# Splitting the edge sums and reordering three engines' hand-written turns in the last stage of a graph network kernel

## Chip, cores, metric

One NeuronCore of a Trainium2 chip runs the whole program. The metric is the device time of one launch in microseconds (us); the median of three runs stands for a kernel.

## What is computed

The reference is two layers of a graph network on 6250 nodes with 256 features and 100000 directed edges, sorted by their target node. Each layer adds a graph part, a mixing part and an expert part to its input. The part that matters here is layer 1, from which the last stage of the kernel comes:

```python
alpha = leaky_relu(a_src[src] + a_dst[dst], 0.2)        # 4 heads; self loops added
amax = segment_max(alpha, dst)
ex = exp(alpha - amax[dst])
agg = segment_sum(xp[src] * (ex / segment_sum(ex, dst)[dst])[..., None], dst)
gat = elu(agg + bias)                                   # graph attention
fx = mix(xn)             # projections, linear attention per node, hyperbolic maps
x = x + gat + fx
x = x + shared_mlp(ln(x)) + top2_of_4_experts(ln(x))
```

## The kernel before

The kernel is written by hand for the engines: every wait is a semaphore wait that stands in the code, and nothing reorders the instructions. It runs in stages; the one that is changed is the last, `layer1_outputs`, which takes some 1750 of the 4177 us. It works on 49 tiles of 128 nodes. The edges of a tile are padded to 18 steps of 128 edges (`STEPS = 18`, `HALF = 9`).

What is done to one tile is cut into some twenty parts for each engine, and three strings, `DVE_ORDER`, `ACT_ORDER` and `PE_ORDER`, give the order of the parts within a turn. `name@late` means that in turn u the part `name` is done for tile u - late. So a tile's work is spread over about five turns, and an engine works on several tiles within a turn. Of turn u:

- **VectorE (DVE)** does, in this order: `build` (L1986, the 128 x 2304 mask of tile u: which edge belongs to which node), `exponents` of tile u-1, `finish` of u-2 (L2055 to L2066; waits until that tile's edge sums are done), `scan` of u (L1994), `norm` of u-3 (L2092), `tangent` (L2071), `scale` of u-1 (L2050, two instructions that multiply the gathered rows by their edge weight), `last_of_run`, `gate_1`, `sum_up`, `gate_2`, `node_max`, `gate_3` (its last instruction is L2135), `weigh` of u-3 (L2139, L2141), `attend` of u (L2097 to L2106) and `outputs` of u-3 (L2147). Then `build` of the next tile follows.
- **ScalarE (ACT)** starts a turn with `expand` of tile u-1 (L1850, widens the mask to float32 for the sums; waits for the sums of the tile before, since there is one buffer), then `rows` of u (L1854, copies what `scan` reads), `exps` of u-1 (L1874 to L1877), `st0` and the rest. It ends with `square3`, `copies0`, `mixed_turned`, `copies1` and `square2` (L1903, the norm of the next tile).
- **TensorE (PE)** does `scores` of u (L2182), `residual` (L2248), `turn_run` (L2196), `st0` (L2190), `turned` of u-3 (L2255, waits for `norm`), `st1`, `layer_1` of u-3 (L2263 to L2271), `st2`, `pick` (L2202), `sums` of u-1 (L2219, 36 matmul records: 18 steps in two records each), `layer_2` of u-3 (L2277, L2279), `lift0` of u+1 (L2227, L2229), `fetch` of u (L2210), `turn_weighed` (L2285, L2288) and `outputs` (L2292 to L2297) of u-3, `turn_mixed` of u (L2240), `lift1`.
- **GpSimd (POOL)** has no order string. It gathers the source rows of the edges, one indirect DMA for each step (L1820), and computes inverse roots for the three other engines (L1829 to L1834):

```python
def gather(t, steps):
    if t >= 3:
        pool.wait_ge(s["agg_done"], t - 2)
    for j in steps:
        pool.indirect_dma_start(messages[:, t % 3, j, :], ...)
for turn in range(T + 3):
    if turn + 1 < T:
        gather(turn + 1, range(EARLY))          # EARLY = 5
    roots(turn)       # waits for square2 of this tile; norm and tangent wait for it
    if turn + 1 < T:
        gather(turn + 1, range(EARLY, STEPS))
```

`messages` has three buffers, so the gathers of tile u+2 write where tile u-1 stood and must wait for the sums of tile u-1, of which `agg_done` tells. The numbering of POOL's loop is by one ahead of what is seen in time: its five early gathers of tile u+2 fall at the end of turn u, just before the roots with which turn u+1 goes on. The semaphore `roots_ready` is raised behind L1834.

The program's listing of what the diff touches:

Of the kernel before, what the change touches and what calls it, by code (L numbers as in the profile page):

```python
# [55 lines left out]
EARLY = 5  # L56
DVE_ORDER = ("build@0 exponents@1 finish@2 scan@0 norm@3 tangent@1 scale@1 last_of_run@0 gate_1@3 sum_up@2 gate_2@3 "
             "node_max@0 gate_3@3 weigh@3 attend@0 outputs@3")
ACT_ORDER = ("expand@1 rows@0 exps@1 st0@0 elu@2 xf_turned@3 st1@0 scale@0 square4@1 tanh@2 layer_1@3 st2@0 gates@3 picks@0 relu@-1 "
             "ratios@3 layer_2@3 fetches@0 weights@3 hx_turned@3 square3@0 copies0@-1 mixed_turned@0 copies1@-1 square2@-1")  # L60
PE_ORDER = ("scores@0 residual@1 turn_run@0 st0@0 turned@3 st1@0 layer_1@3 st2@0 pick@0 sums@1 layer_2@3 "
            "lift0@-1 fetch@0 turn_weighed@3 outputs@3 turn_mixed@0 lift1@-1")


class Ctx:
# [1609 lines left out]
def layer1_outputs(nc, g):  # L1675


    with ExitStack() as ctx:
# [60 lines left out]
        s = {n: sem("e_" + n) for n in names}  # L1739
# [12 lines left out]
        def turns(parts, order):  # L1752

            steps = [item.split("@") for item in order.split()]
            for turn in range(-1, T + 4):
                for name, late in steps:
                    t = turn - int(late)
                    if 0 <= t < T:
                        parts[name](t)
# [86 lines left out]
        def _(act):  # L1846
# [111 lines left out]
            def hx_turned(t):  # L1958
# [7 lines left out]
                   "square4": square4, "tanh": tanh, "xf_turned": xf_turned, "layer_1": layer_1, "gates": gates, "ratios": ratios,  # L1966
                   "layer_2": layer_2, "weights": weights, "hx_turned": hx_turned}, ACT_ORDER)

# [209 lines left out]
        def _(pe):  # L2178
# [6 lines left out]
            def turn_spread(r):  # L2185
                def part(t):
                    pe.wait_ge(s["spread_ready"], t + 1)
                    pe.wait_ge(s["st_copied"], t * 3 + r)
                    for j in range(6):
                        last = pe.transpose(st_ps[:, j * P:(j + 1) * P], spread_h[:, t % 2, r * 6 + j, :], ident_h[:, :])  # L2190
                    last.then_inc(s["st_done"], 1)
                return part
# [17 lines left out]
                    last = pe.matmul(fetch_ps[:, j * 24:(j + 1) * 24], spread_t[:, j, :], node_h[:, :, :].rearrange("p k n -> p (k n)"), start=True, stop=True)  # L2210
                last.then_inc(s["fetched_done"], 1)

            def sums(t):
                pe.wait_ge(s["agg_ready"], t)
                pe.wait_ge(s["expanded"], t + 1)
                for half in range(2):
                    pe.wait_ge(s["scaled"], t * 2 + half + 1)
                    for j in range(half * HALF, half * HALF + HALF):
                        last = pe.matmul(agg_ps[:, 0:D + 4], spread[:, j, :], messages[:, t % 3, j, 0:D + 4], start=j == 0, stop=j == STEPS - 1)  # L2219
                last.then_inc(s["agg_done"], 1)  # L2220

            def lift(r):
                def part(t):
                    pe.wait_ge(s["h_in"], t + 1)
                    pe.wait_ge(s["m_copied"], t * 2 + r)
                    for c in range(3):
                        pe.transpose(m_ps[0][:, c * P:(c + 1) * P], conv_in[:, t % 2, r * 3 + c, :], g.ident[:, :])  # L2227
                    for c in range(3):
                        last = pe.matmul(m_ps[1][:, c * P:(c + 1) * P], conv_in[:, t % 2, r * 3 + c, :], w_pw[:, r * 3 + c, :], start=True, stop=True)  # L2229
                    last.then_inc(s["m_done"], 1)  # L2230
                return part
# [59 lines left out]
            def outputs(t):  # L2291
# [4 lines left out]
                for c in range(2):  # L2296
                    last = pe.matmul(f_ps[1][:, 0:D], hid_x2t[:, c, :], x_w3[:, c, :], start=False, stop=c == 1)  # L2297
                last.then_inc(s["expert_done"], 1)
            pe.wait_ge(s["weights"], LOADS)
            turns({"scores": scores, "st0": turn_spread(0), "st1": turn_spread(1), "st2": turn_spread(2), "turn_run": turn_run, "pick": pick, "fetch": fetch,  # L2300
                   "sums": sums, "lift0": lift(0), "lift1": lift(1), "turn_mixed": turn_mixed, "residual": residual, "turned": turned, "layer_1": layer_1, "layer_2": layer_2,
                   "turn_weighed": turn_weighed, "outputs": outputs}, PE_ORDER)


# [100 lines left out]
```

## Time and profile before

| | |
|---|---|
| median of three runs | 4182.02 us (4179.39 to 4182.55) |
| the profiled execution, whole | 4179.22 us |
| its span, first to last instruction | 4177.5 us |
| busy over the span: PE, DVE, ACT, POOL | 77%, 60%, 42%, 55% |
| granted TensorE clock, mean of the span | 0.862 |
| last stage, 2530 to 4046 us: PE, DVE, ACT, POOL busy | 1216.0, 1174.2, 841.9, 995.7 us of 1516 |

Times in the rows are microseconds from the start of the span. The last stage is very regular: each turn repeats the same pattern of about 35 us on every engine. One turn, from 3271.2 to 3306.1 us, is therefore shown as the model of all; it is called the model turn.

### The profile page before, as it was taken

Reading aid. Unit: us, or ns where it says so; the run is one execution under the profiler, and the core shown is the slowest. Engines: PE = TensorE matmul, PEld = TensorE weight load, DVE = VectorE, ACT = ScalarE, POOL = GpSimd, SP = SyncE. Lnnn points to the kernel's source line nnn. Section 1 sums busy time; section 2 is a strip of 40 time slices with the busy share of each in tenths; the row PEclk is TensorE's granted clock in tenths of the full one; section 3 lists DMA queues with packets and bytes.
Section 4 is the critical chain, followed back from the end, with each engine's and each line's share of the span. In section 5 each row is a group of like instructions: output and inputs, shape, how many; then the busy total and the mean of one; then the engine's idle time right before and its main releaser. Section 6 shows DMA issues by size and latency. Waiting matters only on the chain. (4 is left out here: it accounts for less than half of the span.)

```text
span 4177.5 us, 60280 instructions
## 1 busy us (share of the span) xinstructions
PE 3227.6 (77%) x18623; PEld 2783.2 (67%) x18623; DVE 2509.4 (60%) x6851; ACT 1762.4 (42%) x4710; POOL 2294.1 (55%) x2269
## 2 busy tenths in 40 slices
PE   0269978988989778999468558888878778888787
PEld 0147767877878667888457546666766666676665
DVE  6445455666656552000576467777777777777775
ACT  0025534444444232333123255555555555555553
POOL 2167777777777402222440276666666666666660
PEclk9989999999999859999789767777787887778877
DMA  4153344444444315766344533333333333333330
GB/s 137 43 186 101 107 120 130 128 126 127 127 129 133 81 60 198 234 235 227 112 143 130 156 93 94 94 95 95 95 92 92 94 95 93 94 93 93 93 89 12
DMA packets 320776, 488.38 MB, mean 117 GB/s; under 512 B 55601, under 2 KB 242188, under 8 KB 320460
## 3 DMA queue, kind: packets, MB, share of 16 engines
q0 software_dynamic: 94752, 264.28, 22.8%
q1 hardware_dynamic: 225707, 220.27, 16.6%
q8 instruction: 151, 2.47, 0.3%
q14 instruction: 166, 1.35, 0.1%
HBM read 398.73 MB, written 85.63 MB: 116 GB/s over the span
## 5 line engine op out<-in xcount | busy, mean ns | idle before, releaser
L1820 POOL DMA_INDIRECT e_messages<-att_table,e_src x882 | 1039.8, 1179 | 293.1 <-issue 293.1
L761 POOL DMA_INDIRECT b_messages<-sup_table,e_src x882 | 890.0, 1009 | 275.2 <-issue 268.7
L962 PE MATMUL b_agg<-b_messages,b_spread 128*128 128x256 f32 x1764 | 430.2, 394 | 84.0 <-DMA b_messages<-sup_table,e_src 84.0
L962 PEld LDWEIGHTS b_agg<-b_messages,b_spread 128*128 128x128 f32 x1764 | 334.1, 197 | 135.1 <-issue 89.5
L2219 PE MATMUL e_aggps<-e_messages,e_spread 128*128 128x260 f32 x1764 | 402.9, 388 | 0.0
L2219 PEld LDWEIGHTS e_aggps<-e_messages,e_spread 128*128 128x128 f32 x1764 | 334.7, 192 | 49.4
L1330 POOL DMA_INDIRECT d_rows<-xe_table,slot_token x112 | 105.8, 945 | 409.5 <-PE d_turn L1370 259.7
L772 ACT ACTIVATE b_spread<-b_mask,e_weight 128x128 f32<-128x128 bf16 x882 | 267.4, 392 | 125.5 <-PE b_agg L962 123.7
L1359 DVE TENSOR_TENSOR d_y<-d_down,d_w 128x512 f32<-128x512 f32 x56 | 38.8, 692 | 387.4 <-PE d_down L1391 387.4
L2050 DVE TENSOR_TENSOR e_messages<-e_messages 128x2304 f32<-128x2304 f32 x98 | 247.7, 2566 | 0.0
L1391 PE MATMUL d_down<-d_w,d_hidden 128*128 128x256 f32 x896 | 202.5, 379 | 0.0
L1041 PEld LDWEIGHTS b_q<-b_h1t,b_w 128*128 128x128 f32 x1568 | 196.7, 204 | 3.7
L806 ACT ACTIVATE b_hidden<-b_q,b_b 128x128 f32<-128x128 f32 x392 | 111.8, 368 | 203.8 <-PE b_q L1041 203.8
L1041 PE MATMUL b_q<-b_h1t,b_w 128*128 128x128 f32 x1568 | 195.6, 286 | 0.0
L1023 PE MATMUL b_down<-b_w,b_hidden 128*128 128x256 f32 x784 | 182.3, 386 | 1.6 <-ACT b_hidden L806 1.6
L1391 PEld LDWEIGHTS d_down<-d_w,d_hidden 128*128 128x128 f32 x896 | 166.2, 190 | 20.2
L2240 PE MATMUL e_f<-ident,e_mixed 128*128 128x128 f32 x196 | 53.2, 425 | 154.6 <-DVE e_mixed L2106 154.6
L2097 DVE RECIPROCAL e_divisor<-e_divisor 128x512 f32<-128x512 f32 x49 | 164.0, 3346 | 0.4
L1023 PEld LDWEIGHTS b_down<-b_w,b_hidden 128*128 128x128 f32 x784 | 145.1, 190 | 25.0 <-ACT b_hidden L806 2.2
L1829 POOL TENSOR_SCALAR e_bounded<-e_rootin 128x4 f32<-128x4 f32 x52 | 16.8, 324 | 259.9 <-ACT e_squares L1903 207.8
L2271 PE MATMUL e_f<-e_xft,e_xw 128*128 128x128 f32 x784 | 153.5, 379 | 0.0
L1655 PEld LDWEIGHTS c_conv<-c_pairt,c_wconv 128*128 128x128 f32 x1176 | 150.2, 204 | 4.6
(442 smaller groups left out, 7513.3 us busy)
## 6 DMA issues: line engine op xcount, KB each, us to landing
d_w<-L_ffn_down SPq DMA_DIRECT2D x56, 640.0 KB, 5.1
d_w<-L_ffn_up SPq DMA_DIRECT2D x56, 514.0 KB, 4.0
conv<-c_conv SPq DMA_DIRECT2D x49, 384.0 KB, 2.8
e_conv<-conv SPq DMA_DIRECT2D x49, 384.0 KB, 3.6
y_table<-d_y SPq DMA_DIRECT2D x56, 256.0 KB, 2.2
b_messages<-sup_table,e_src POOLq DMA_INDIRECT x882, 2.8
e_messages<-att_table,e_src POOLq DMA_INDIRECT x882
att_table<-c_table SPq DMA_DIRECT2D x49, 134.0 KB, 2.0
```

The costliest lines, as they stand in the source:

```text
L761: pool.indirect_dma_start(messages[:, q % MSG, j, :], None, g.sup_table[:, :], bass.IndirectOffsetOnAxis(ap=g.e_src[:, e:e + 1], axis=0)). ...
L772: last = act.activation(spread[:, q % SPR, j, :], mask[:, q % MSK, j, :], ACT.Copy, scale=g.e_weight[:, e:e + 1])
L962: last = pe.matmul(agg_ps[t % 2][:, 0:D], spread[:, q % SPR, c % HALF, :], messages[:, q % MSG, c % HALF, :], start=j == 0, stop=j == STEP ...
L1023: pe.matmul(down_ps[:, 0:D], hidden[:, o, :], w_2[:, o, :], start=o == 0, stop=False)
L1041: last = pe.matmul(up_ps[u][:, (o % 4) * P:(o % 4 + 1) * P], w_1[:, c, o * P:(o + 1) * P], h1_t[:, c, :], start=c == 0, stop=c == 1)
L1391: last = pe.matmul(down_ps[i % 2][:, r * D:(r + 1) * D], hidden[:, i % 2, c, r * P:(r + 1) * P], w_2[:, i % WB, c * D:(c + 1) * D], start= ...
L1655: last = pe.matmul(out, w_conv[:, c, o * P:(o + 1) * P], pair_t[:, b, 2 + c, :], start=c == 0, stop=c == 1)
L1820: pool.indirect_dma_start(messages[:, t % 3, j, :], None, g.att_table[:, :], bass.IndirectOffsetOnAxis(ap=g.e_src[:, t * STEPS + j:t * STE ...
L2050: dve.tensor_tensor(features, features, messages[:, t % 3, part, D:D + 4].unsqueeze(3).broadcast_to([P, HALF, 4, 64]), ALU.mult).then_inc( ...
L2097: dve.reciprocal(divisor[:, :, :], divisor[:, :, :])
L2219: last = pe.matmul(agg_ps[:, 0:D + 4], spread[:, j, :], messages[:, t % 3, j, 0:D + 4], start=j == 0, stop=j == STEPS - 1)
L2271: last = pe.matmul(f_ps[0][:, e * P:(e + 1) * P], x_w1[:, e, c, :], xf_t[:, c, :], start=c == 0, stop=c == 1)
```

## The change

Nothing that is computed changes, and no instruction is added or taken out. In the last stage,

- ACT does `rows` and `exps` ahead of `expand`;
- PE does `st0` ahead of `turn_run`;
- PE's `sums` is cut into `sums0` (steps 0 to 8) in the old place and `sums1` (steps 9 to 17) behind `outputs`, ahead of `turn_mixed`; the accumulation stays in its own PSUM bank meanwhile. `agg_done` is raised at the end of `sums1`.

```diff
-ACT_ORDER = ("expand@1 rows@0 exps@1 st0@0 elu@2 xf_turned@3 st1@0 ...
+ACT_ORDER = ("rows@0 exps@1 expand@1 st0@0 elu@2 xf_turned@3 st1@0 ...
-PE_ORDER = ("scores@0 residual@1 turn_run@0 st0@0 turned@3 st1@0 layer_1@3 st2@0 pick@0 sums@1 layer_2@3 "
-            "lift0@-1 fetch@0 turn_weighed@3 outputs@3 turn_mixed@0 lift1@-1")
+PE_ORDER = ("scores@0 residual@1 st0@0 turn_run@0 turned@3 st1@0 layer_1@3 st2@0 pick@0 sums0@1 layer_2@3 "
+            "lift0@-1 fetch@0 turn_weighed@3 outputs@3 sums1@1 turn_mixed@0 lift1@-1")
...
-            def sums(t):
-                pe.wait_ge(s["agg_ready"], t)
-                pe.wait_ge(s["expanded"], t + 1)
-                for half in range(2):
+            def sums(half):
+                def part(t):
+                    pe.wait_ge(s["agg_ready"], t)
+                    pe.wait_ge(s["expanded"], t + 1)
                     pe.wait_ge(s["scaled"], t * 2 + half + 1)
                     for j in range(half * HALF, half * HALF + HALF):
                         last = pe.matmul(agg_ps[:, 0:D + 4], spread[:, j, :], messages[:, t % 3, j, 0:D + 4], start=j == 0, stop=j == STEPS - 1)
-                last.then_inc(s["agg_done"], 1)
+                    if half:
+                        last.then_inc(s["agg_done"], 1)
+                return part
```

## Rows read from the trace of the kernel before

**Rows 1.** Who waited for whom, 2530 to 4046 us: total, times, longest
```profile
POOL e_bounded L1829 <- ACT e_squares L1903: 185.8, 43, 6.7
DVE e_hidx L2139 <- PE e_f L2279: 57.3, 43, 2.0
```

**Rows 2.** DVE in the model turn, in order of time: start, duration, instruction
```profile
3277.88 0.41 DVE L2092 TENSOR_SCALAR e_xf<-e_xrows,e_mv,e_root 128x256 f32<-128x256 f32 x1 [1.13 <-POOLq L1835]
...
3294.61 0.16 DVE L2135 TENSOR_TENSOR e_weightx<-e_weightx,e_second 128x4 f32<-128x4 f32 x1
3295.45 0.42 DVE L2139 TENSOR_TENSOR e_hidx<-e_f,e_xb 128x256 f32<-128x256 f32 x1 [0.68 <-PE e_f L2279]
3295.95 0.42 DVE L2141 SCALAR_TENSOR_TENSOR e_hidx<-e_hidx,e_weightx 128x256 f32<-128x256 f32 x1
...
3302.80 2.55 DVE L1986 TENSOR_TENSOR e_spreadh<-node,e_dst 128x2304 bf16<-128x2304 f32 x1
```

**Rows 3.** ACT at the start of the model turn
```profile
3273.93 2.10 ACT L1850 CAST e_spread<-e_spreadh 128x2304 f32<-128x2304 bf16 x1
3275.93 0.36 ACT L1854 COPY e_rowst<-e_rowps 72x256 f32<-72x256 f32 x1
```

**Rows 4.** POOL in the model turn, roots first, last early gather last
```profile
3274.12 0.34 POOL L1829 TENSOR_SCALAR e_bounded<-e_rootin 128x4 f32<-128x4 f32 x1 [5.68 <-ACT e_squares L1903]
...
3297.49 0.95 POOL L1820 DMA_INDIRECT e_messages<-att_table,e_src  x1 [0.30 <-issue]
...
3302.91 3.26 POOL L1820 DMA_INDIRECT e_messages<-att_table,e_src  x1 [0.30 <-issue]
```

**Rows 5.** PE in the model turn
```profile
3276.80 0.38 PE L2196 MATMUL e_rowps<-ident,e_run 72*128 72x72 f32 x1 [2.41 <-DVE e_run L1994]
...
3285.99 8.14 PE L2219 MATMUL e_aggps<-e_messages,e_spread 128*128 128x260 f32 x36
...
3302.60 1.12 PE L2240 MATMUL e_f<-ident,e_mixed 128*128 128x128 f32 x4 [3.24 <-DVE e_mixed L2106]
```

**Rows 6.** DVE, the first `norm` and the one 44 turns later
```profile
2501.16 0.41 DVE L2092 TENSOR_SCALAR e_xf<-e_xrows,e_mv,e_root 128x256 f32<-128x256 f32 x1 [4.13 <-POOLq L1835]
...
4053.30 0.41 DVE L2092 TENSOR_SCALAR e_xf<-e_xrows,e_mv,e_root 128x256 f32<-128x256 f32 x1 [1.13 <-POOLq L1835]
```

**Rows 7.** POOL in two early turns, last early gathers and the roots behind them
```profile
2464.03 0.24 POOL L1829 TENSOR_SCALAR e_bounded<-e_rootin 128x4 f32<-128x4 f32 x1
2466.70 1.04 POOL L1831 TENSOR_TENSOR e_root<-e_bounded,e_exponent 128x4 f32<-128x4 f32 x1 [2.43 <-issue]
...
2489.13 2.16 POOL L1820 DMA_INDIRECT e_messages<-att_table,e_src  x1 [0.30 <-issue]
...
2495.35 0.95 POOL L1820 DMA_INDIRECT e_messages<-att_table,e_src  x1 [0.30 <-issue]
2496.37 0.24 POOL L1829 TENSOR_SCALAR e_bounded<-e_rootin 128x4 f32<-128x4 f32 x1
2499.38 1.04 POOL L1831 TENSOR_TENSOR e_root<-e_bounded,e_exponent 128x4 f32<-128x4 f32 x1 [2.76 <-issue]
```

**Rows 8.** DVE in the later of these turns, the mask of a tile
```profile
2487.92 2.55 DVE L1986 TENSOR_TENSOR e_spreadh<-node,e_dst 128x2304 bf16<-128x2304 f32 x1
```

**Rows 9.** PE in a turn in which it waits for `weigh`
```profile
4133.89 0.44 PE L2288 MATMUL e_f<-ident,e_hidx 128*128 128x128 f32 x2 [0.29 <-DVE e_hidx L2141]
...
4135.31 1.13 PE L2297 MATMUL e_f<-e_xw,e_hidx2t 128*128 128x256 f32 x4
```

**Rows 10.** Stretches of the model turn: length, PE busy (instructions), granted clock, DMA
```profile
3274.40:3276.80 2.40, 0.00 (x0) 1.00 0.26 88
...
3299.40:3302.60 3.20, 0.00 (x0) 0.70 0.37 107
3302.60:3306.10 3.50, 3.02 (x13) 0.50 0.26 77
```

**Rows 11.** PE, the first edge sums of the stage
```profile
2443.73 9.92 PE L2219 MATMUL e_aggps<-e_messages,e_spread 128*128 128x260 f32 x36
```

More of the change, by code:

```diff
@@ L58 @@
              "node_max@0 gate_3@3 weigh@3 attend@0 outputs@3")
-ACT_ORDER = ("expand@1 rows@0 exps@1 st0@0 elu@2 xf_turned@3 st1@0 scale@0 square4@1 tanh@2 layer_1@3 st2@0 gates@3 picks@0 relu@-1 "
+ACT_ORDER = ("rows@0 exps@1 expand@1 st0@0 elu@2 xf_turned@3 st1@0 scale@0 square4@1 tanh@2 layer_1@3 st2@0 gates@3 picks@0 relu@-1 "
              "ratios@3 layer_2@3 fetches@0 weights@3 hx_turned@3 square3@0 copies0@-1 mixed_turned@0 copies1@-1 square2@-1")
-PE_ORDER = ("scores@0 residual@1 turn_run@0 st0@0 turned@3 st1@0 layer_1@3 st2@0 pick@0 sums@1 layer_2@3 "
-            "lift0@-1 fetch@0 turn_weighed@3 outputs@3 turn_mixed@0 lift1@-1")
+PE_ORDER = ("scores@0 residual@1 st0@0 turn_run@0 turned@3 st1@0 layer_1@3 st2@0 pick@0 sums0@1 layer_2@3 "
+            "lift0@-1 fetch@0 turn_weighed@3 outputs@3 sums1@1 turn_mixed@0 lift1@-1")
 class Ctx:
@@ L2300, in _ @@
             turns({"scores": scores, "st0": turn_spread(0), "st1": turn_spread(1), "st2": turn_spread(2), "turn_run": turn_run, "pick": pick, "fetch": fetch,
-                   "sums": sums, "lift0": lift(0), "lift1": lift(1), "turn_mixed": turn_mixed, "residual": residual, "turned": turned, "layer_1": layer_1, "layer_2": layer_2,
+                   "sums0": sums(0), "sums1": sums(1), "lift0": lift(0), "lift1": lift(1), "turn_mixed": turn_mixed, "residual": residual, "turned": turned, "layer_1": layer_1, "layer_2": layer_2,
                    "turn_weighed": turn_weighed, "outputs": outputs}, PE_ORDER)
```

## The prediction

> **What bounds the kernel now.** I read the page first for where the time is, then the waits of the last stage, then one turn of it engine by engine, and last its first turns, where POOL is what the others wait for. The reader is to see that the 35 us turn closes over DVE, and that POOL's slack is small against what the change does to it.
>
> The turn repeats. `norm` stands at 2501.16 and, 44 turns later, at 4053.30 [rows 6]: 1552.14 / 44 = 35.28 us a turn. In the model turn the chain runs so: ACT's `square2` ends and POOL's roots start at 3274.12, having waited 5.68 us for it [rows 4]; `norm` starts at 3277.88 [rows 2]; DVE is then busy almost without a pause up to L2135, which ends at 3294.77; it waits 0.68 us for PE's `layer_2` [rows 2]; `weigh` ends at 3296.37, then `attend`, then `outputs` and `build` at 3302.80. `attend` releases PE, ACT and the next `square2`, and so the next roots. Over the stage POOL waits for `square2` 185.8 / 43 = 4.3 us a turn, and DVE waits in front of L2139 57.3 / 43 = 1.33 us a turn [rows 1]. That last wait is what can be won: `layer_2` is queued behind all 36 matmuls of the edge sums (8.14 us from 3285.99) [rows 5].
>
> **The change, part by part.**
>
> 1. `rows` and `exps` ahead of `expand`. The 2.0 us of L1850 no longer stand in front of `rows` [rows 3], so `scan` comes 2 us earlier. It buys nothing on DVE: the next thing in its queue is `norm`, which already waits 1.13 us for the roots [rows 2]; that wait becomes 3.1 us. `expand` itself ends about 1 us later, at some 3277, and is needed at 3285.99. `st0` ahead of `turn_run` fills PE's 2.41 us pause [rows 5] with no more than 0.85 us of work that is off the chain. I take 0 for all of it; if ACT's copies came earlier by all of that, the ends would be -0.4 and 0 us a turn, and only while DVE does not decide.
>
> 2. `sums0` in the old place, `layer_2` behind it. Half of 8.14 us is 4.07, so `layer_2` comes 4 us earlier: the sums end at 3294.13 and L2139 starts at 3295.45 now, 1.3 us for `layer_2`, so 3290.06 + 1.3 = 3291.4, ahead of L2135's end. `weigh` then starts at 3294.85 and ends at 3294.85 + 0.42 + 0.08 + 0.42 = 3295.77 in place of 3296.37. This is 0.60 us in the model turn, more in the turns where PE's clock is late. With nothing else the turn would be DVE's alone: 35.28 falls to about 34.33 (the model turn's 34.93, 3271.20 to 3306.13, less 0.60).
>
> 3. `sums1` behind `outputs`. When PE waits for `weigh`, its last output matmul ends 4135.31 + 1.13 - (4133.89 - 0.06) = 2.61 us after it [rows 9]. So `outputs` ends at 3298.38 and `sums1`, 4.15 us from the overlapped start at 3298.24, at 3302.39. On PE it fills a pause (`turn_mixed` waits 3.24 us there [rows 5]). But `agg_done` now comes at 3302.4 instead of 3294.1. Who waits for it: `expand` and `finish`, both in the next turn, and POOL's five early gathers, which stand in POOL's queue **ahead of the roots**. Before, the first of them started at 3297.49 [rows 4], some 3 us after the sums; now it can't start before about 3302.5. Behind them wait the roots, and behind these `norm`, `tangent`, ACT's `scale` and all of the turn.
>
> 4. What five gathers and the roots cost at that place. `build` starts 6.43 us behind `weigh` (3302.80 - 3296.37 [rows 2]), so at 3302.20, and ends at 3304.75. The first gather starts inside it, and a gather that does so ends 0.82 us after the mask: in the model turn it takes 3.26 us and ends at 3306.17, with the mask ending at 3305.35 [rows 2, 4]; in the early turn 2491.29 against 2490.47 [rows 7, 8]. The other four run at 0.95 + 0.30 = 1.25 us each. This very sequence (a gather held by the mask, four more, then roots with no pause) stands in the early turn: mask ends 2490.47, last gather ends 2496.30, L1829 at 2496.37, `norm` at 2501.16 [rows 6, 7, 8]. That is 10.69 us from the mask's end to `norm`. The roots are slow there: 4.79 us from L1829 to `norm` against 3.76 in the model turn [rows 2, 4], since L1831 starts 3.01 us behind L1829; one turn earlier it was 2.67 [rows 7]. So 10.35 to 10.69; I take 10.69, the turn that has a `norm` and a full DVE as the later ones do.
>
> **Sum.** `norm` at 3304.75 + 10.69 = 3315.44 less 3277.88: a turn of 37.56 us, or 37.22 by the lower end. With rounding I take 37.5. Each of the 44 intervals of [rows 6] has early gathers: 44 x (37.50 - 35.28) = +98 us. In the turns behind, with no gathers left, the gain of part 2 stays: 1.6 and 0.6 us and some more, about -3. So +95 us on the profiled execution's own 4179.2 us (span 4177.5 and 1.7 around it): 4274. The median of the runs lies 2.8 us above that execution; I put the forecast at **4275 us**, 2.2% slower.
>
> The hold by the mask is the dearest term, 2.1 us a turn: with it the last gather ends at 3304.75 + 5.83 = 3310.6, without it at 3302.5 + 5 x 0.95 + 4 x 0.30 = 3308.4. The Trainium skill (SBUF — State Buffer, "SBUF: two separate sides") has a rule that speaks against putting gathers there: a DMA whose descriptors GpSimd writes is starved while VectorE holds the pair of ports that the two share, and goes on right after. It names perf-mode copies for this; whether a broadcasting compare counts is settled by the 3.26 us row, not by the page. Read narrowly (no such copy, no hold) the sum would be the fourth rival's; by the rule as the trace shows it, it is mine.
>
> **The rivals.**
>
> - *One gather slips in ahead of the mask.* `sums1` ends only 0.2 us after `build` starts in my sum. If PE is 0.4 us faster there, one gather is over before the mask, and the hold takes the second: 1.25 us less, 44 x 1.25 = 55, 4220 us. For: the thin margin. Against: PE's part is taken from a turn at full clock, and can hardly be faster.
> - *PE at half clock when `sums1` comes.* The clock was granted in full until a pause of 2.40 us and one of 3.20 us, and was 0.50 behind them [rows 10]; the first sums of the stage, after a long pause, took 9.92 us instead of 8.14 [rows 11]. In the new order PE waits for `fetch`'s input, for `gate_3` and for `weigh`, each for less than 1 us, but close together. At half speed `sums1` takes 4.1 us more and the matmuls of `outputs` some 1.6 (of the 2.61, the rest is ACT's), so they end at 3308.1; five gathers with nothing to hold them take 5.95, so the last ends 3314.2 instead of 3310.6: +3.6 us a turn, 4275 + 158 = 4433. If a third of the turns have it, 4328. Up to 1 us of PE's lateness costs nothing, since the mask holds the gather anyway. Against: the pauses that brought the clock down were far longer.
> - *Faster.* If the gathers' wait is absorbed (because POOL has 4.3 us of slack on average, and 5.68 in the model turn), what stays is part 2: 44 x (34.33 - 35.28) = -42, with the tail -45: 4137 us. It decides if five gathers end before the next `square2`, near 3308.4: they would have to be released by 3302.4 and find neither mask nor slow roots. They are released just then, but the mask alone puts them at 3310.6.
> - *No change.* The release is late, but the mask does not hold the gather (it is another gather that writes, or the order is the other way): last gather 3302.5 + 5.95 = 3308.4, `norm` 4.86 later at 3313.3: 35.4 us a turn, with the tail some +3: 4185 us. Against: every gather that started within a mask in the rows was held.
>
> **Chances and range.** My sequence 0.65 (own range 4255 to 4295: turns of 37.1 to 38.0 us); a gather ahead of the mask 0.07; half clock in a part of the turns 0.13; faster 0.07; no change 0.05; something else, slower, 0.03. What can be told from no change is about 0.2%, 8 us. So slower 0.88, same 0.05, faster 0.07. The range 4220 to 4340 holds the first two and half clock in up to 40% of the turns.
>
> **What would show it.** Right: POOL's wait for ACT in front of L1829 gone, with a wait of some 5 us in front of the first early gather in its place; in each turn a gather of about 3.1 us at the mask; L1831 some 3 us behind L1829; DVE's wait in front of `norm` at 4 us or more; no wait left in front of L2139; PE's sums in two groups of 18 and no pause ahead of `turn_mixed`; a turn of 37.5 us. Wrong: POOL still waiting for `square2` and turns under 35 us (the faster rival), `sums1` near 8 us (half clock), or the early gathers all of 0.95 us. The forecast hangs most on the time at which `sums1` ends against `build`, and on the slow roots.

## The result and the profile after

The changed kernel takes 4272.85 us in the median of three runs (4262.30 to 4274.89) against 4182.02 us: 1.0214 times as long, 95% interval 1.0196 to 1.0232. The forecast was 4275 us. The profiled execution took 4274.89 us, its span 4273.1 us.

Who waited for whom in the last stage after the change, 2530 to 4150 us (total, times, longest), the answer to [rows 1]:

```profile
POOL e_messages L1820 <- PE e_aggps L2219: 308.8, 44, 8.4
...
DVE e_xf L2092 <- POOLq L1835: 267.2, 43, 6.9
```

Before, POOL waited for ACT's `square2` in front of the roots, 4.3 us a turn, and DVE for `layer_2` in front of L2139, 1.33 us a turn. Both rows are gone. In their place POOL waits 308.8 / 44 = 7.0 us a turn for the edge sums in front of its first early gather, and DVE 6.2 us for the roots in front of `norm`. The chain that ended last says the same for the whole program: it was PE's for 19% of the span and POOL's for 6%,

```profile
PE 19%; issue 7%; POOL 6%; DVE 4%; ACT 2%; DVEq 2%; POOLq 1%; ACTq 1%
```

and now it is:

```profile
POOL 18%; issue 15%; DVE 6%; POOLq 3%; DVEq 2%; PE 1%; ACT 0%; ACTq 0%
```

The turn, by `norm` as in [rows 6]:

```profile
2505.36 0.41 DVE L2092 TENSOR_SCALAR e_xf<-e_xrows,e_mv,e_root 128x256 f32<-128x256 f32 x1 [5.47 <-POOLq L1835]
...
4154.38 0.41 DVE L2092 TENSOR_SCALAR e_xf<-e_xrows,e_mv,e_root 128x256 f32<-128x256 f32 x1 [6.23 <-POOLq L1835]
```

1649.02 / 44 = 37.48 us, against 35.28 before: +97 us over the 44 turns. What lies ahead of them is 4.2 us longer (over all kernels of this document, whose earlier stages are the same, the first `norm` stands between 2498.4 and 2505.4) and what lies behind them 5.5 us shorter: +95.6 us of span.

The turns come in two kinds. POOL in one of the first kind, which begins with `norm` at 3478.55; it answers to [rows 4, 7]:

```profile
3496.73 0.95 POOL L1820 DMA_INDIRECT e_messages<-att_table,e_src  x1 [0.30 <-issue]
3502.39 2.97 POOL L1820 DMA_INDIRECT e_messages<-att_table,e_src  x1 [4.71 <-PE e_aggps L2219]
3505.66 0.94 POOL L1820 DMA_INDIRECT e_messages<-att_table,e_src  x1 [0.30 <-issue]
...
3509.60 0.95 POOL L1820 DMA_INDIRECT e_messages<-att_table,e_src  x1 [0.30 <-issue]
3510.62 0.24 POOL L1829 TENSOR_SCALAR e_bounded<-e_rootin 128x4 f32<-128x4 f32 x1
3513.32 1.05 POOL L1831 TENSOR_TENSOR e_root<-e_bounded,e_exponent 128x4 f32<-128x4 f32 x1 [2.46 <-issue]
```

This is the forecast sequence: the last of the 13 later gathers ends, POOL waits, the first early gather is held by the mask, four more follow, then the roots with no pause. DVE in the same turn, the end of `gate_3`, `weigh` and `build`:

```profile
3494.56 0.16 DVE L2135 TENSOR_TENSOR e_weightx<-e_weightx,e_second 128x4 f32<-128x4 f32 x1
3494.64 0.42 DVE L2139 TENSOR_TENSOR e_hidx<-e_f,e_xb 128x256 f32<-128x256 f32 x1
3495.13 0.43 DVE L2141 SCALAR_TENSOR_TENSOR e_hidx<-e_hidx,e_weightx 128x256 f32<-128x256 f32 x1
...
3501.98 2.55 DVE L1986 TENSOR_TENSOR e_spreadh<-node,e_dst 128x2304 bf16<-128x2304 f32 x1
```

No wait is left in front of L2139, the mask starts 6.42 us after `weigh`, and the held gather ends at 3505.36, 0.83 us after the mask. `norm` follows at 3515.11: a turn of 36.56 us. PE in this turn, its waits for `gate_3` and for `weigh`:

```profile
3494.87 0.27 PE L2287 MATMUL e_f<-ident,e_weightx 128*5 128x128 f32 x1 [0.99 <-DVE e_weightx L2135]
3495.61 0.44 PE L2290 MATMUL e_f<-ident,e_hidx 128*128 128x128 f32 x2 [0.48 <-DVE e_hidx L2141]
```

The turn after it is of the second kind. PE there, from the same two waits on, and POOL's first and last early gathers:

```profile
3531.43 0.27 PE L2287 MATMUL e_f<-ident,e_weightx 128*5 128x128 f32 x1 [0.99 <-DVE e_weightx L2135]
3532.17 0.44 PE L2290 MATMUL e_f<-ident,e_hidx 128*128 128x128 f32 x2 [0.48 <-DVE e_hidx L2141]
...
3534.35 2.08 PE L2299 MATMUL e_f<-e_xw,e_hidx2t 128*128 128x256 f32 x4
3536.22 5.74 PE L2219 MATMUL e_aggps<-e_messages,e_spread 128*128 128x260 f32 x18
```

```profile
3542.23 0.94 POOL L1820 DMA_INDIRECT e_messages<-att_table,e_src  x1 [7.99 <-PE e_aggps L2219]
...
3547.41 0.95 POOL L1820 DMA_INDIRECT e_messages<-att_table,e_src  x1 [0.30 <-issue]
```

The clock tells the two apart; the same stretch of PE's work, from `weigh` to the end of `sums1`, in the first and in the second turn (length, busy, granted clock, DMA):

```profile
3495.70:3502.20 6.50, 6.50 (x31) 1.00 0.23 65
3532.60:3542.00 9.40, 9.40 (x29) 0.64 0.18 54
```

At half clock for a part of it (1.2 of 2.4 GHz), `sums1` ends 3.3 us later, after the mask; so no gather is held, and the turn is 37.75 us. PE's two waits are the same in both turns, 0.99 and 0.48 us, and the granted clock is 1.00 through them in both; only in the second does it fall behind them.

Taking each of the 44 turns by the length of its `sums1`, 13 have it at full clock throughout (4.1 us) and 31 do not (4.7 to 5.8 us). The 13 take 36.87 us in the mean (36.45 to 37.52), the 31 take 37.73 us (36.56 to 38.41). The two turns shown lie 1.2 us apart, the means 0.87 us. The kinds overlap, because in both some turns have their `gate_3` up to 0.8 us later than others, and because in 5 of the 31 the first early gather still starts in the last part of the mask.

### The profile page after: what moved, and what is told of

It reads as the page before. It is cut to its first block and busy times, and to the rows that moved or that the text cites. A ratio compares the mean times of both kernels' runs of the same rounds, so it can differ in the third digit from the quotient of the medians.

```text
span 4273.1 us, 60329 instructions
## 1 busy us (share of the span) xinstructions
PE 3199.6 (75%) x18623; PEld 2752.9 (64%) x18623; DVE 2504.5 (59%) x6851; ACT 1770.6 (41%) x4710; POOL 2247.7 (53%) x2269
## 5 line engine op out<-in xcount | busy, mean ns | idle before, releaser
L1820 POOL DMA_INDIRECT e_messages<-att_table,e_src x882 | 995.0, 1128 | 588.6 <-PE e_aggps L2219 308.8
L2219 PE MATMUL e_aggps<-e_messages,e_spread 128*128 128x260 f32 x1764 | 446.8, 412 | 0.0
L2219 PEld LDWEIGHTS e_aggps<-e_messages,e_spread 128*128 128x128 f32 x1764 | 364.1, 209 | 63.9
L2257 PE MATMUL e_f<-ident,e_xf 128*128 128x128 f32 x98 | 33.0, 439 | 289.7 <-DVE e_xf L2092 289.7
L2257 PEld LDWEIGHTS e_f<-ident,e_xf 128*128 128x128 f32 x98 | 14.0, 200 | 297.5 <-DVE e_xf L2092 297.4
L2092 DVE TENSOR_SCALAR e_xf<-e_xrows,e_mv,e_root 128x256 f32<-128x256 f32 x49 | 20.2, 413 | 280.6 <-POOLq L1835 280.6
L2097 DVE RECIPROCAL e_divisor<-e_divisor 128x512 f32<-128x512 f32 x49 | 164.0, 3346 | 0.4
```

The lines of the kernel that those rows point to most:

```text
L1820: pool.indirect_dma_start(messages[:, t % 3, j, :], None, g.att_table[:, :], bass.IndirectOffsetOnAxis(ap=g.e_src[:, t * STEPS + j:t * STE ...
L2097: dve.reciprocal(divisor[:, :, :], divisor[:, :, :])
```

## The experiments

All were timed in five rounds beside the kernel before on the same chip. Ratios are to the kernel before, with the 95% interval; "turn" is the mean of the same 44 intervals. The experiments stand in three sets, in which the kernel before took 4180.73 us (1, 2, 3, 7), 4182.45 us (4, 5, 8, 9) and 4177.9 us (6, 10); across the sets, ratios are compared, not times.

**1. The reorderings alone**

```diff
-ACT_ORDER = ("expand@1 rows@0 exps@1 st0@0 ...
+ACT_ORDER = ("rows@0 exps@1 expand@1 st0@0 ...
-... residual@1 turn_run@0 st0@0 ...
+... residual@1 st0@0 turn_run@0 ...          # sums in one piece, old place
```

> The kernel before with ACT's new order and st0 ahead of turn_run, the sums in one piece in their old place. My theory (the whole loss is the later agg_done in front of POOL's early gathers and roots): these two edits lie beside DVE's wait for the roots, so no change, 4174 to 4186 us. Rival (the reordering of ACT or PE itself moves the turn): outside that, up to 0.35 us a turn faster (-16 us) or, if ACT's later expand or PE's later turn_run is missed, slower by 0.3 us a turn (+13 us). To be seen: scan about 2 us earlier, DVE's wait in front of norm at some 3 us in place of 1.1.

4168.93 us, 0.9975 (0.9966 to 0.9984), turn 35.07 us. The wait moved as expected, but there is a small gain, 0.25%, where I had said none:

```profile
DVE e_xf L2092 <- POOLq L1835: 131.2, 42, 3.4
```

131.2 / 42 = 3.1 us in front of `norm`, as worked out. The short turns are 34.9 us in both kernels; the long ones of 35.9 us and more are gone (the longest here is 35.6), and the granted clock of the span is 0.874 in place of 0.862. This fits PE keeping its clock longer, with `st0` and an earlier `turn_run` in its pause; which of the two does it was not tried.

**2. The split alone** (the changed kernel with the two lines of experiment 1 taken back)

> The changed kernel with the old order of ACT and the old place of st0: the split alone. My theory: all of the loss is here, 4262 to 4285 us, turns of about 37.5 us. Rival (the reorderings carry a part of the loss): clearly under 4260 us.

4273.95 us, 1.0221 (1.0207 to 1.0235), turn 37.54 us. The whole loss is in the split.

**3. Two early gathers in place of five, in the changed kernel**

```diff
-EARLY = 5
+EARLY = 2
```

> The changed kernel with two gathers of a tile ahead of the roots in place of five. My theory: three gathers of 1.25 us leave the way to the roots; the two that stay end before the next square2, so POOL waits for square2 again and the turn closes over DVE: 32.5 to 34.3 us a turn, 4055 to 4140 us. A rival in which PE (sums1 late, half clock) or DVE sets the 37.5 us turn whatever POOL does: no change from the changed kernel, 4265 to 4280 us. A rival in which the gathers behind the roots then land too late for the score copy of the next tile: a DMA wait in front of L1989 and more than 4150 us.

4150.91 us, 0.9930 (0.9916 to 0.9944), turn 34.53 us. The loss turns into a gain with PE's and DVE's orders untouched. The median is 11 us above what I had given: POOL waits for `square2` again, but only 51.0 us in 43 turns, and `sums1` is still late, and partly at half clock in 29 of 44 turns. The expectation had another reason for more than 4150 us, gathers that land too late for the score copy; between 2530 and 4000 us no wait of DVE in front of L1989 is seen.

**4. Four early gathers**

```diff
-EARLY = 5
+EARLY = 4
```

> The changed kernel with four early gathers in place of five. If the released gathers in front of the roots are the chain, one gather less is worth its 0.95 + 0.30 us in every turn: 37.48 - 1.25 = 36.2 us a turn, 44 x 1.25 = 55 us, 4218 us (4205 to 4230). If the turn closes elsewhere, no change (4265 to 4280).

4225.89 us, 1.0109 (1.0093 to 1.0124), turn 36.42 us: 47 us for one gather, 1.06 us a turn in place of 1.25. The released gathers are the chain, one by one: L1829 starts 1.22 us earlier behind `norm` in the mean, nearly the whole 1.25. Most of the missing 0.2 us is in the roots, which take 4.65 us in place of 4.49. Only 5 turns of 44 have `sums1` at full clock here, against 13; what that costs was not measured by itself.

**5. Control: two early gathers in the kernel before**

> The kernel before with two early gathers. Control: POOL waits 4.3 us a turn for square2 there, so gathers taken out from in front of the roots must be worth nothing: 4174 to 4186 us, roots at 3.76 us as before. A rival in which EARLY = 2 is better by itself, whatever the sums do: 4150 us or less.

4179.41 us, 0.9995 (0.9986 to 1.0004), turn 35.31 us. Where POOL's wait for `square2` covers them, the three gathers are worth nothing.

**6. A fourth buffer for the gathered rows, in the changed kernel**

```diff
-        messages = sb("e_messages", [P, 3, STEPS, TBL])
+        messages = sb("e_messages", [P, 4, STEPS, TBL])
...
-                if t >= 3:
-                    pool.wait_ge(s["agg_done"], t - 2)
+                if t >= 4:
+                    pool.wait_ge(s["agg_done"], t - 3)
```

(with `t % 4` and a fourth semaphore where the buffers are named)

> The changed kernel, all its orders and EARLY = 5 kept, with a fourth buffer for the gathered rows: the gathers of tile u+2 then wait for the sums of tile u-2, long done, in place of u-1. If the wait on agg_done alone carries the loss, it is gone: POOL waits for square2 again and the split keeps its gain in weigh, 34.0 to 34.6 us a turn, 4120 to 4150 us, although sums1 still ends late and partly at half clock. Rival (the split order is slow on PE or DVE by itself, or the mask's hold and the slow roots are paid whenever the gathers come): 4180 us or more.

4128.19 us, 0.9884 (0.9869 to 0.9899), turn 34.24 us. All orders and the five gathers are as in the changed kernel; only what they wait for is gone. POOL waits for ACT again, 97.7 / 43 = 2.3 us a turn:

```profile
POOL e_bounded L1829 <- ACT e_squares L1903: 97.7, 43, 4.2
```

This is the most direct evidence for the mechanism: between this kernel and the changed one lie 3.3%, some 140 us.

**7. The second half behind `fetch`**

```diff
-... fetch@0 turn_weighed@3 outputs@3 sums1@1 turn_mixed@0 ...
+... fetch@0 sums1@1 turn_weighed@3 outputs@3 turn_mixed@0 ...
```

> The changed kernel with sums1 directly behind fetch, ahead of turn_weighed and outputs: the matmuls of the second half then end near 19.4 us behind norm in place of 23.6 to 26.8, about when POOL's thirteen later gathers end (19.1). My theory: the early gathers are released in time, weigh keeps its gain, 32.5 to 34.3 us a turn, 4055 to 4140 us. Rival (splitting the sums is dear by itself, or outputs now comes too late for DVE): 4180 us or more. If the half clock of sums1 comes from the pauses ahead of weigh, then sums1 is at full clock here in nearly every turn, near 4.2 us.

4127.54 us, 0.9870 (0.9855 to 0.9885), turn 34.22 us. `sums1` takes 4.19 us in all 44 turns. With it PE works through the time in which it had waited for `gate_3`, and `agg_done` comes 19.4 to 20.2 us behind `norm`, in the mean 19.6, some 0.4 us after the 13 later gathers. Three buffers are enough.

**8. The same with two early gathers**

> The kernel with sums1 behind fetch, and two early gathers in place of five. There POOL already waits 1.4 us for square2, but the roots take 4.55 us from L1829 to norm against 3.76 before. If the slow roots come from gathers issued shortly before them, they fall back to 3.8 and the turn from 34.2 to some 33.5 us: 4095 us (4085 to 4110). If not, no change, 4120 to 4132. If the sixteen gathers behind the roots land too late for the next score copy, slower.

4118.44 us, 0.9855 (0.9840 to 0.9870), turn 33.99 us; the roots take 4.36 us from L1829 to `norm` in place of 4.55. The interval overlaps that of experiment 7, so a gain is not shown clear of noise. In the mean the roots did not fall back to 3.76, so this expectation was missed; they did, to 3.79 us in the mean, in the 14 turns in which POOL waited 2 us or more in front of L1829, and not in the other 30 (4.62 us).

**9. PE's pauses filled, in the changed kernel**

```diff
+            def fill(n):
+                for _ in range(n):
+                    pe.transpose(st_ps[:, 6 * P:7 * P], ident_h[:, :], ident_h[:, :])
+
             def turn_weighed(t):
+                fill(8)
                 pe.wait_ge(s["hidden2_ready"], t + 1)
...
+                fill(5)
                 pe.wait_ge(s["hx_ready"], t + 1)
```

> The changed kernel with 8 idle bf16 transposes ahead of turn_weighed's first wait and 5 ahead of its wait for weigh, into an unused part of a PSUM tile (extra work, nothing reads it). In the changed kernel sums1 ran at full clock in 13 of 44 turns (about 36.9 us a turn) and partly at half clock in 31 (about 37.7). Theory A (PE's short pauses ahead of weigh bring the clock down): sums1 near 4.1 us in nearly all turns, the first early gather in the mask, 36.6 to 36.9 us a turn, 4230 to 4250 us. Theory B (the half clock comes from elsewhere, or the fill itself delays outputs): sums1 still 5 to 6 us in most turns and 4265 to 4290 us.

4240.45 us, 1.0143 (1.0127 to 1.0158), turn 36.81 us. Thirteen transposes a turn whose result nothing reads make the kernel 0.7%, some 30 us, faster. `sums1` is at full clock in 43 of 44 turns, and these take 36.80 us in the mean, as the 13 of the changed kernel do (36.87); the sums in the stage, first in this kernel, then in the changed one (mean ns of one record at the end of the busy part):

```profile
L2219 PE MATMUL e_aggps<-e_messages,e_spread 128*128 128x260 f32 x1529 | 353.5, 385 | 0.0
```

```profile
L2219 PE MATMUL e_aggps<-e_messages,e_spread 128*128 128x260 f32 x1558 | 394.2, 411 | 0.0
```

Between the two profiled executions, 38 us apart, 29 us are the 44 turns (0.67 us each) and 9 us what lies behind them.

**10. Four buffers and the filled pauses**

> The kernel with four buffers and the 13 filling transposes as well. If the half clock of sums1 is now what delays turn_mixed and square2, it is some 0.5 us a turn faster than the kernel with four buffers alone, 4095 to 4125 us; if the turn closes over DVE and the roots anyway, the same as it.

4105.27 us, 0.9828 (0.9814 to 0.9841), turn 33.65 us: 0.6 us a turn faster than experiment 6, and the fastest kernel of this study, 1.7% under the kernel before and, by the two ratios, 3.8% under the changed one.

## Why the prediction held, point by point

- **The reorderings are worth 0.** Nearly: 0.25% faster alone (experiment 1). That `norm` swallows the earlier `scan` was right; what an earlier start does to PE's clock I left out.
- **`layer_2` early wins DVE's wait in front of L2139.** Right, and the wait is gone in every turn. I took its size from the model turn, 0.60 us. That turn has one of the smallest waits (0.68 us against a mean of 1.33), because its `gate_3` ends late, 16.89 us behind `norm`: so it does in 21 of 44 turns before the change (16.8 to 17.3), in the other 23 it ends at 16.1 to 16.6. So I had `weigh` end 17.89 us after `norm`, and it was 17.0 at best and 17.29 in the mean. The mean wait stood in [rows 1]; the absolute times should have been taken from several turns.
- **`agg_done` late, five gathers behind it, roots behind them.** Right; shown by experiments 3 to 7, and a gather taken out is worth 1.06 us a turn, near its 1.25 us (4, with 5 as control). The same gathers cost nothing with another buffer or with `sums1` at another place.
- **The mask holds the first gather.** Right where `sums1` ends before the mask does. In the 44 turns after the change 18 gathers start inside a mask, and all 18 end 0.81 to 0.83 us behind it. DVE being busy does not hold a gather by itself: 60 gathers start inside the 3.35 us reciprocal of `attend` (L2097), and each takes 0.94 to 0.95 us. No run took the hold away; its price, 2 us, rests on these rows.
- **The slow roots.** Mis-sized by 0.30 us: 4.49 us in the mean from L1829 to `norm`, not 4.79. I took the higher of two early turns.
- **Full clock at `sums1`.** This is the step that failed. I gave half clock 0.13 and 3.6 us a turn; it came in 31 of 44 turns, which at 3.6 us each would have made 4387 us, and it cost 0.87 us each (37.73 less 36.87, before rounding). It covered only a part of `outputs` and `sums1`, so that `sums1` ended 2.9 us later in the mean and not 5.7, and of these 2 us would have gone to the hold anyway: a gather released after the mask is not held by it.

So the time was met by luck: its errors cancelled. In the full-clock turns I was 0.7 us too high: `weigh` -0.59, one slower gather +0.19, roots -0.32 make 37.56 into 36.84 us, and 36.87 was measured. The 31 others, 0.87 us longer, add 0.61 us to the mean of all, 37.48 us where 37.5 was forecast; 37.5 is close to the mean of two kinds of turn, and not the length of most turns of either. Two smaller errors cancelled as well: the ends of the span were forecast at -3 us and came to +4.2 and -5.5, and the prediction names 2.8 us between the profiled execution and the median but adds only 1 of them (4274 and 2.8 are 4277).

The Trainium skill (SBUF — State Buffer, "SBUF: two separate sides") says that a DMA issued from GpSimd gets no descriptors while VectorE, in a 2-port perf mode, holds the ports that the two share. The trace shows such a hold: the gather that met the mask took 2.97 us, the other four early ones 0.94 to 1.14. But the mask is a comparison of two inputs (TENSOR_TENSOR) and not a copy, as in the Trainium skill's example; which ports it holds, no run here shows.

Of the clock, the trace shows that the same two pauses, 0.99 and 0.48 us, were followed by half clock in one of the two turns shown and not in the other. Experiment 9, which shortened them (to 0.36 and 0.19 us in the turn that begins at 3498.72 us), left `sums1` partly at half clock in 1 turn of 44; in experiments 2, 3, 4 and 6, which left them as they were, it was so in 25 to 39 turns. So the pauses have a part in it, but they do not decide alone, and what tells the two kinds of turn apart is open. The Trainium skill (TensorE: Matmul & The Clock Gate, "Why this matters for your kernels") advises against long pauses between bursts of matmuls; here pauses of 1 us and less already had a part in it.

## What to carry to other kernels

Before a signal is moved later, list everybody who waits for it, and what stands behind that wait in the waiter's queue: here three buffers tied the gathers to the sums, and the gathers stood ahead of the roots that everyone needs. A wait is absorbed only if the slack is larger than the delay plus all the queued work that it pushes along; 4.3 us of slack stood against 5 us of delay, 2 us of hold and a slower root in the full-clock turns, and against 7.9 us of delay and the slower root in the others. If work must fill a pause, prefer a place that raises the signal before anyone asks for it (experiment 7), and then look at the clock that the engine has there.

## What the runs showed that I had not expected

- Work on PE that nothing reads can pay. Thirteen transposes a turn raised the mean granted clock of the profiled execution from 0.863 to 0.885 and took some 30 us off the changed kernel, and 23 us off the one with four buffers.
- The time of POOL's roots goes with how long POOL had waited in front of them. In experiment 6 they took 3.66 us from L1829 to `norm` in all 25 turns with a wait of 2 us or more, and 4.69 to 6.93 us in the 13 with a wait under 1 us; in the changed kernel, where the roots follow the gathers with no pause, 4.35 to 5.36 us. In experiments 3, 7 and 8, with mostly 0 to 2 us between, they varied from turn to turn, with waits of up to 4.7 us in front of L1831. Taking gathers out brought little of it back in the mean. What L1831 waits for is open; no run took it apart.
